# A selective scan (Mamba) rebuilt: scan input in PSUM, channel blocks outside the states, the second batch element prepared between the scans of the first

### What does this kernel compute?

```python
H, E, N, R, K, B, L = 128, 256, 16, 64, 4, 2, 1024
hs = _layernorm(hidden_states, ln_w, ln_b)
proj = hs @ in_proj_w + in_proj_b
x, gate = jnp.split(proj, [E], axis=-1)
x = jax.nn.silu(_causal_dw_conv(x, conv_w, conv_b))
dbc = jnp.einsum('ble,ep->blp', x, x_proj_w)
dt_r, Bm, Cm = jnp.split(dbc, [R, R + N], axis=-1)
dt = jax.nn.softplus(jnp.einsum('blr,re->ble', dt_r, dt_proj_w) + dt_proj_b)
A = -jnp.exp(A_log)
def step(h, inp):                       # over the 1024 tokens
    x_t, dt_t, B_t, C_t = inp
    dA = jnp.exp(dt_t[..., None] * A)
    h = dA * h + dt_t[..., None] * B_t[:, None, :] * x_t[..., None]
    return (h, jnp.einsum('ben,bn->be', h, C_t))
y = ys + x * D                          # then gated and projected out
```

### What does the change do?

- One pass makes both norms: the mean of x, the centred x, and one variance v; the second norm's inverse root is taken from v directly, as Ln of v(1+eps)+eps^2. The first norm's value, which only the residual needs, is worked out beside the later steps.
- The preparation ahead of the first item is that of batch element 0 alone, and of its softplus that of channel block 0 alone. The rest, and all of batch element 1, is dealt out over the items: TensorE products by a table of items, one bank of PSUM for them; SiLU at item 17, the Sigmoids at items 8 and 32, three softplus chains (three steps of each on GpSimd, with the product dt*x) from items 1, 25 and 31.
- The order of the items is batch, channel block, state. The rows of B and C are spread for each item, so twice as often, and ScalarE copies C's row out of PSUM for each item.
- VectorE does multiplication and scan of one item, then of the next. The multiplication writes to a tile in PSUM (`u_ps`) and the scan reads it there, and the decay from SBUF; it writes the state to SBUF as before. Four states are held, where there were five.
- y of one channel block is held in PSUM; it is drained once for each block and batch element, in PSUM and from there to SBUF.
- In the other blocks only the counts of the shared norm events change.

The diff, cut to its core:

```diff
--- before.py
+++ after.py
...
-MB_ITEMS = BATCH * STATES * EB
+
+MB_ITEMS = BATCH * EB * STATES
+MB_EPS2 = EPS * EPS / (1.0 + EPS)
+MB_DECAYS, MB_STATES_HELD = 4, 4
+
+
+MB_X = [("x", eb, h) for eb in (1, 0) for h in range(2)]
+MB_PREP = (
+    MB_X + [("conv", 0, h) for h in range(2)] + [("rank", 0, h) for h in range(2)]
+    + [("dt", eb, h) for eb in range(EB) for h in range(2)] + [("gate", eb, h) for eb in range(EB) for h in range(2)],
+    MB_X + [("conv", eb, h) for eb in range(EB) for h in range(2)] + [("rank", 0, h) for h in range(2)]
+    + [("dt", eb, h) for eb in range(EB) for h in range(2)] + [("gate", eb, h) for eb in range(EB) for h in range(2)],
+)
+
+MB_TICKS = {
+    0: (0, None), 1: (1, None), 2: (2, None), 3: (3, None), 4: (4, (0, 1)), 5: (4, (2,)), 6: (4, (3,)),
+    7: (5, (0, 1)), 8: (5, (2,)), 9: (5, (3,)), 10: (6, (0, 1)), 11: (6, (2,)), 12: (6, (3,)),
+    13: (7, (0, 1)), 14: (7, (2,)), 15: (7, (3,)), 18: (8, None), 20: (9, None), 22: (10, None), 23: (11, None),
+    24: (12, None), 25: (13, None), 26: (14, None), 27: (15, None), 28: (16, None), 29: (17, None),
+}
+MB_SILU_TICK = 17
+MB_SOFTPLUS_TICK = {1: (0, 1), 25: (1, 0), 31: (1, 1)}
+MB_SIGMOID_TICK = {8: 0, 32: 1}
...
+    def product(b, p, taps=None):
+        kind, eb, h = MB_PREP[b][p]
+        ps = mb_bank(m, b, p)
+        before = (b, p - (1 if b else 4))
+        if b and p == 0:
+            before = 0, max(k for k in range(len(MB_PREP[0])) if k % 4 == 3)
+        if before[1] >= 0:
+            event, count = mb_emptied(*before)
+            pe.wait_ge(sem[event], count)
+        if kind in ("x", "gate"):
+            k = eb + (EB if kind == "gate" else 0)
+            pe.wait_ge(sem["mb_xn"], 2 * b + h + 1)
+            pe.eng.matmul(ps, c.in_w[:, k * P:(k + 1) * P], m.xn[:, COLS[2 * b + h]],
+                          start=True, stop=True).then_inc(sem[f"mb_{kind}"])
...
+    for p in range(len(MB_PREP[0])):
+        product(0, p)
+    spread_b(0)
+    for h in range(2):
+        spread_c(0, h)
+    for i in range(MB_ITEMS):
+        b, eb, n = mb_part(i)
+        if i + 1 < MB_ITEMS:
+            spread_c(i + 1, 0)
+        if i >= 2:
+            add_to_y(i - 2, 0)
+        if i in MB_TICKS:
+            product(1, *MB_TICKS[i])
+        if b == 1 and eb == 0 and n in (3, 5):
+            project_out(0, n // 4)
+        if i + 1 < MB_ITEMS:
+            spread_b(i + 1)
+            spread_c(i + 1, 1)
+        if i >= 2:
+            add_to_y(i - 2, 1)
...
+    def second_norm(ch):
+        logs = sem["mb_norm2_logs"]
+        act.wait_ge(sem["mb_var"], ch + 1)
+        act.eng.activation(m.inv2[ch], m.banks[4 + ch], ACT.Ln, bias=m.eps2[:, 0:1], scale=1.0 + EPS).then_inc(logs)
+        act.eng.activation(m.inv1[ch], m.banks[4 + ch], ACT.Ln, bias=c.eps[:, 0:1]).then_inc(sem["mb_norm1_ln"])
+        act.wait_ge(logs, 3 * ch + 1)
+        act.eng.activation(m.inv2[ch], m.inv2[ch], ACT.Exp, scale=-0.5).then_inc(logs)
+        act.wait_ge(logs, 3 * ch + 2)
+        act.eng.activation(m.sq2[ch], m.inv2[ch], ACT.Square, scale=(1.0 + EPS) ** 0.5).then_inc(logs)
...
+    def decay(i):
+        b, eb, n = mb_part(i)
+        act.wait_ge(sem["mb_dt"], b * EB + eb + 1)
+        act.wait_ge(sem["mb_start"], 1)
+        if i >= MB_DECAYS:
+            act.wait_ge(sem["mb_scan"], i - MB_DECAYS + 1)
+        else:
+            act.wait_ge(sem["x_residual"], 2 + i // 2 * 2)
+        act.eng.activation(m.d_a[i % MB_DECAYS], m.dt[b][:, eb, :], ACT.Exp,
+                           scale=m.neg_a[:, eb, n:n + 1]).then_inc(sem["mb_decay"])
...
+        if (p := mb_product_due(i, 1)) is not None:
...
+        if i + 1 < MB_ITEMS:
+            copy_c(i + 1, 0)
+        if i + 2 < MB_ITEMS:
+            decay(i + 2)
+        if i + 1 < MB_ITEMS:
+            copy_c(i + 1, 1)
+        if i == MB_SILU_TICK:
+            for n, (h, eb) in enumerate((h, eb) for h in range(2) for eb in range(EB)):
+                act.wait_ge(sem["mb_conv_out"], 4)
+                act.eng.activation(m.xs[1][:, eb, HALF[h]], m.xs[1][:, eb, HALF[h]], ACT.Silu).then_inc(sem["mb_xs"])
+            load_logs(act)
+        if i in MB_SIGMOID_TICK:
+            b = MB_SIGMOID_TICK[i]
+            act.wait_ge(sem["mb_gate_out"], 4 * b + 4)
+            act.eng.activation(m.gate[b][:], m.gate[b][:], ACT.Sigmoid).then_inc(sem["mb_sigmoid"])
+            load_logs(act)
...
+    def drain(b, eb):
+        dve.wait_ge(sem["mb_y"], STATES * (EB * b + eb + 1))
+        dve.eng.scalar_tensor_tensor(m.y_ps[:], m.xs[b][:, eb, :], c.d_skip[:, eb:eb + 1], m.y_ps[:],
+                                     ALU.mult, ALU.add).then_inc(sem["mb_skip"])
+        dve.wait_ge(sem["mb_skip"], EB * b + eb + 1)
+        dve.wait_ge(sem["mb_sigmoid"], b + 1)
+        dve.eng.tensor_tensor(m.dtx[b][:, eb, :], m.y_ps[:], m.gate[b][:, eb, :], ALU.mult).then_inc(sem["mb_gated"])
...
+    for i in range(MB_ITEMS):
+        b, eb, n = mb_part(i)
+        if i >= STATES:
+            dve.wait_ge(sem["mb_dtx"], b * EB + eb)
+        dve.wait_ge(sem["mb_b"], i + 1)
+        if i:
+            dve.wait_ge(sem["mb_scan"], i)
+        dve.eng.tensor_tensor(m.u_ps[:], m.dtx[b][:, eb, :], m.b_ps[:], ALU.mult).then_inc(sem["mb_input"])
+        if (p := mb_product_due(i, 1)) is not None and MB_PREP[1][p][0] == "rank":
+            rest_of_bc(1, p)
+        if i - 5 in MB_SOFTPLUS_TICK:
+            b1, eb1 = MB_SOFTPLUS_TICK[i - 5]
+            dt = m.dt[b1][:, eb1, :]
+            dve.wait_ge(sem["mb_soft"], 3 * (b1 * EB + eb1))
+            dve.eng.scalar_tensor_tensor(dt, dt, 0.0, m.log1p, ALU.max, ALU.add).then_inc(sem["mb_dt"])
+        if n == 2 and i > STATES:
+            drain(*mb_part(i - 3)[0:2])
+        if b == 1 and eb == 0 and n in (4, 6):
+            add_out(0, n // 6)
+        dve.wait_ge(sem["mb_decay"], i + 1)
+        dve.wait_ge(sem["mb_input"], i + 1)
+        if i >= MB_STATES_HELD:
+            dve.wait_ge(sem["mb_y"], i - MB_STATES_HELD + 1)
+        dve.eng.tensor_tensor_scan(m.state[i % MB_STATES_HELD], m.d_a[i % MB_DECAYS], m.u_ps[:], 0.0,
+                                   ALU.mult, ALU.add).then_inc(sem["mb_scan"])
+        if i == 0:
+            for ch in range(2, NCH):
+                first_norm(ch)
+    drain(BATCH - 1, EB - 1)
...
         pool.wait_ge(sem["mb_scan"], i + 1)
-        pool.wait_ge(sem["mb_c_out"], 2 * s + 2)
-        pool.eng.tensor_tensor(m.state[i % 5], m.state[i % 5], m.c_sb[s % 2], ALU.mult).then_inc(sem["mb_hc"])
+        pool.wait_ge(sem["mb_c_out"], 2 * i + 2)
+        pool.eng.tensor_tensor(m.state[i % MB_STATES_HELD], m.state[i % MB_STATES_HELD], m.c_sb[i % 3],
+                               ALU.mult).then_inc(sem["mb_hc"])
+        if i - 1 in MB_SOFTPLUS_TICK:
+            b, eb = MB_SOFTPLUS_TICK[i - 1]
+            g = b * EB + eb
+            pool.wait_ge(sem["mb_logs"], 3 * g + 2)
+            pool.wait_ge(sem["mb_dt"], g)
+            pool.eng.tensor_scalar(m.dtx[b][:, eb, :], m.e_neg, 1.0, -1.0, ALU.add, ALU.add).then_inc(soft)
...
+        work = sb("mb_work", [P, MB_DECAYS + MB_STATES_HELD, SEQ])
+        m.d_a = [work[:, i, :] for i in range(MB_DECAYS)]
+        m.state = [work[:, MB_DECAYS + i, :] for i in range(MB_STATES_HELD)]
+        m.inv1, m.sq1 = ([work[:, 2 * (ch // 2) + k, HALF[ch % 2]] for ch in range(NCH)] for k in range(2))
+        m.inv2, m.sq2 = ([work[:, MB_DECAYS + 2 * k + ch // 2, HALF[ch % 2]] for ch in range(NCH)] for k in range(2))
+        m.c_sb = [sb(f"mb_c{i}", [P, SEQ])[:] for i in range(3)]
+        m.e_neg, m.log1p = (sb(f"mb_{k}", [P, SEQ])[:] for k in ("e_neg", "log1p"))
+        tiles = [mem.enter_context(nc.psum_tensor(f"mb_{k}_ps", [P, 2 * CH], F32)) for k in ("y", "c", "b", "u")]
+        m.banks = [tile[:, HALF[h]] for tile in tiles for h in range(2)]
+        m.y_ps, _, m.b_ps, m.u_ps = tiles
+        m.c_ps = m.banks[2]
...
```

More of the change, by code:

```diff
@@ new lines, with mb_product_due, mb_part, mb_emptied @@
+MB_TICKS = {
[4 rows of a table added]
+}
+MB_SILU_TICK = 17
+MB_SOFTPLUS_TICK = {1: (0, 1), 25: (1, 0), 31: (1, 1)}
+MB_SIGMOID_TICK = {8: 0, 32: 1}
+def mb_product_due(i, lag=0):
+    p, taps = MB_TICKS.get(i - lag, (None, None))
+    return p if taps is None or TAPS - 1 in taps else None
+def mb_part(i):
+    be, n = divmod(i, STATES)
+    return (*divmod(be, EB), n)
+def mb_emptied(b, p):
+    kind, eb, h = MB_PREP[b][p]
+    if kind == "x":
+        return "mb_x_out", 4 * b + (1 - eb) * 2 + h + 1
+    if kind == "conv":
+        return ("mb_conv_out", eb * 2 + h + 1) if b else ("mb_xs", 2 * h + 1)
+    if kind == "rank":
+        return "mb_bc", 2 * b + h + 1
+    if kind == "dt":
+        return "mb_z_out", 4 * b + eb * 2 + h + 1
+    return "mb_gate_out", 4 * b + eb * 2 + h + 1
@@ L435, in mamba_pe, with mb_bank @@
+def mb_bank(m, b, p):
+    return m.banks[3] if b else m.banks[p % 4]
 def mamba_pe(c, m):
     pe, sem = c.pe, c.sem
[L437 to L459, removed]
@@ L497, in spread, with spread_b @@
+    def spread_b(i):
```

(167 more changed lines are left out.)

375 lines of the change are left out of this document (159 added, 216 removed).

### What does the profiler show before the change?

The page is one execution under the profiler, slowest core; times in us unless marked ns, Lnnn a source line. Parts: engine busy times, 40 slices in busy tenths (PEclk is TensorE's granted clock), DMA queues, the critical chain, the costliest instruction groups (busy, mean ns, idle before and its releaser), DMA issues. The chain is left out here.

```text
span 2218.4 us, 21568 instructions
## 1 busy us (share of the span) xinstructions
PE 1924.7 (87%) x7304; PEld 1313.7 (59%) x7304; DVE 1397.8 (63%) x2255; ACT 1038.9 (47%) x1437; POOL 1203.9 (54%) x624
## 2 busy tenths in 40 slices
PE   6998467576699798489999999999999999999589
PEld 4773123233377565367777777777777777775356
DVE  5326599799624666256666666666666666665376
ACT  4326633233232423346565655656556555553422
POOL 2340277577345244226666576665766657668344
PEclk8998787788799799699999999999999999999799
DMA  2000000000000100421313213132231322300100
GB/s 84 1 1 1 0 0 0 1 0 0 0 1 1 37 1 22 90 54 42 70 40 65 66 40 70 35 70 59 47 70 36 70 50 56 68 6 15 42 5 15
DMA packets 45758, 73.77 MB, mean 33 GB/s; under 512 B 26800, under 2 KB 28400, under 8 KB 45392
## 3 DMA queue, kind: packets, MB, share of 16 engines
q1 hardware_dynamic: 43584, 71.70, 14.0%
q10 hardware_dynamic: 2032, 0.69, 0.1%
q0 software_dynamic: 32, 0.00, 0.0%
HBM read 20.20 MB, written 1.18 MB: 10 GB/s over the span
## 5 line engine op out<-in xcount | busy, mean ns | idle before, releaser
L1679 POOL TENSOR_TENSOR at_e_lo<-at_e,at_e_hi 128x1024 fp32r<-128x1024 f32 x256 | 614.7, 2401 | 396.0 <-DVE at_e_hi L1652 394.4
L1507 ACT ACTIVATE at_e<-at_ps 128x1024 f32<-128x1024 f32 x256 | 263.1, 1028 | 315.9 <-PE at_ps L1414 315.9
L1499 ACT ACTIVATE at_ps<-at_ps,at_neg_diag 128x1024 f32<-128x1024 f32 x256 | 278.6, 1088 | 116.4 <-DVE at_neg_diag L1567 116.4
L1574 DVE TENSOR_REDUCE at_row_max<-at_ps 128x1 f32<-128x1024 f32 x256 | 311.1, 1215 | 16.3 <-PE at_ps L1393 13.6
L1567 DVE CUSTOM_DVE_ANT_0 at_junk_diag<-at_ps,ident 128x128 bf16<-128x128 f32 x256 | 74.5, 291 | 325.0 <-PE at_ps L1366 325.0
L727 POOL TENSOR_TENSOR mb_work<-mb_work 128x1024 f32<-128x1024 f32 x64 | 211.4, 3323 | 89.9 <-DVE mb_work L707 89.9
L1652 DVE CAST at_e_hi<-at_e 128x1024 fp32r<-128x1024 f32 x256 | 218.8, 855 | 30.4 <-ACT at_e L1507 30.1
L386 POOL TENSOR_TENSOR ffn_lo<-ffn_hid,ffn_hi 128x512 fp32r<-128x512 f32 x96 | 124.1, 1293 | 196.2 <-DVE ffn_hi L313 196.2
L707 DVE TENSOR_TENSOR_SCAN mb_work<-mb_work 128x1024 f32<-128x1024 f32 x64 | 206.0, 3257 | 0.0
L1364 PE MATMUL at_ps<-at_k,at_q 128*128 128x512 f32 x512 | 172.5, 419 | 16.2 <-DMA at_k<-at_qk_lo 14.1
L1393 PE MATMUL at_ps<-at_k,at_q 128*128 128x512 f32 x512 | 174.3, 422 | 11.7 <-DMA at_k<-at_mask_rows 9.7
(11 more groups left out here) (303 smaller groups left out, 3683.8 us busy)
## 6 DMA issues: line engine op xcount, KB each, us to landing
at_q<-at_qk_hi SPq DMA_DIRECT2D x64, 256.0 KB, 3.7
at_k<-at_qk_hi SPq DMA_DIRECT2D x32, 512.0 KB, 5.9
at_q<-at_qk_lo SPq DMA_DIRECT2D x32, 256.0 KB, 6.5
at_k<-at_qk_lo SPq DMA_DIRECT2D x32, 256.0 KB, 6.3
at_recips<-at_recip_row SPq DMA_DIRECT2D x32, 256.0 KB, 3.4
ffn_h_raw<-in_h SPq DMA_DIRECT2D x2, 1024.0 KB, 8.8
at_head_w_raw<-in_w_qkv SPq DMA_DIRECT2D x32, 64.0 KB, 4.2
x<-in_x SPq DMA_DIRECT2D x4, 256.0 KB, 4.7
```

The source lines that it names most:

```text
L1499: act.eng.activation(ps[:], ps[:], ACT.Exp, scale=SCALE, bias=m.small["neg_diag"][s][:, blk:blk + 1], accum_out=m.small["sums"][s][:, blk: ...
L1507: act.eng.activation(m.e[e % 2][:], slot("turned_scores", h, blk)[:], ACT.Exp, scale=SCALE).then_inc(sem["at_exp"])
L1574: dve.eng.tensor_reduce(m.small["row_max"][h % SLOTS][:, blk:blk + 1], slot("best", h, blk)[:], AX.X, ALU.max).then_inc(sem["at_best_out"])
L1679: pool.eng.tensor_tensor(m.e_lo[e % 3][:], m.e[e % 2][:], m.e_hi[e % 3][:].bitcast(F32), ALU.subtract).then_inc(sem["at_lo"])
```

### What were the times without the change?

| what | us |
|---|---|
| median of the runs | 2220.55 |
| the profiled execution, its own time | 2219.72 |
| its span in the profile | 2218.4 |
| first TensorE matmul of the Mamba block (first mean) | starts at 165.62 |
| first multiplication by B (item 0) | starts at 270.2 |
| last matmul that adds to y (item 63) | starts at 575.0 |
| busy in the whole span: PE, DVE, ACT, POOL | 1924.7, 1397.8, 1038.9, 1203.9 |
| TensorE's granted clock over the span | 0.925 of full speed |

### Faster or slower?

Run time went down by 2.7%.

The kernel after takes 2159.16 us, the median of 4 runs (2154.34 to 2168.88), beside 2220.81 us for the kernel before: a ratio of 0.9725, with a 95% interval of 0.969 to 0.9761. That is 61.65 us less where 99 us were forecast, and 1 us above the range. The profiled execution took 2159.68 us, its span is 2158.4 us.

A forecast was written before the change was run, and what follows sets the result against it. VectorE was taken to bound the items, with TensorE close. Savings of 40 us in the items, 57 in the preparation and 2 in the closing part, about 99 us, gave 2121 us, 2090 to 2158 us in 8 of 10 cases.

The forecast's parts named there:

- 99 us were forecast: Whole kernel: 40 us from the items, 57 from the preparation and 2 from the closing part, all on the path.
- The collision of scan and GpSimd ends with a PSUM input: In the items: with its input in PSUM the scan keeps to about 2.3 us and GpSimd to about 2.4 us.
- An item costs VectorE 3.6 us: In the items: multiplication and scan, 1.25 + 2.3 us, and gaps make 3.6 us; 64 items make 230 us.
- 20 us of other VectorE work in the items: In the items: drains, softplus, norm and output steps on VectorE add 20 us to the 230 us.
- 15 us for TensorE and ScalarE's stalls: In the items: TensorE and ScalarE's Sigmoid and SiLU stalls add 15 us.
- 265 were forecast: Sum for the items: 230 plus 20 plus 15 makes 265 us, where 305 us stood.
- 2.7 to 3.1 us an item: TensorE in the items: y at 1.75 us an item, with the doubled spreading some 2.7 to 3.1 us.
- roughly 100 dealt-out instructions of batch element 1, or 44 us: Early items: these dealt-out products, roughly 100 instructions or 44 us, make TensorE the limit there.
- the clock of 0.83: TensorE in the items: the granted clock that was 0.83, named beside 2.7 to 3.1 us an item.
- The preparation falls to about 47 us: Ahead of the items: one norm pass, half the products and copies, one softplus chain leave about 47 of 104.6 us.
- The closing part saves 2 us: Behind the items: the closing part saves perhaps 2 us.
- The rival, that the scan still collides and the time is about 2245 us: Scan collides despite PSUM input: item 1.25 + 4.4 us, items about 390 us, kernel about 2245 us; slower given 0.05.

The follow-up runs named there:

- run 16: No follow-up run: the words are part of "in a long run 16 of them took 7.03 us", where 16 counts fp32 matmul instructions on TensorE.

### Why the direction was right and the size wrong

The main cause of the measured gain of 61.65 us is the shorter preparation ahead of the first item: 48.4 us instead of 104.6 us. By the starts in the traces about 17 us of that come from the norms and about 39 us from the steps behind them, most of which were dealt out under the items; no run separates the two. The items are the long middle part with 64 scans, one for each state of each channel block and batch element; they took 304.9 us instead of 305.4 us, and the closing part gave 4.6 us. The PSUM input of the scan is worth 48 us of the kernel's time, 44 us of it in the items, and what else the change put there, TensorE work above all, used that up.

- **The collision of scan and GpSimd ends with a PSUM input: right.** All 64 scans took 2.273 to 2.290 us, where they had reached 4.475 us, and GpSimd's median multiplication fell from 3.783 to 2.364 us. With the product put back into SBUF, and the wait for a free state buffer with it, scans reached 4.479 us again and the kernel took 2207.18 us, 48 us more than after. The mean of a scan was 2.831 us in that run and 3.257 us before, so part of the collision had gone already without the PSUM input. The Trainium skill says in "SBUF — State Buffer", section "Who interferes with whom", that a VectorE instruction with two SBUF inputs contends with a GpSimd instruction that reads SBUF, and one with at most one SBUF input, outside the two-port modes, does not. By that rule, the trace agrees: the multiplication with one SBUF and one PSUM input took at most 1.221 us before and 1.230 us after.
- **An item costs VectorE 3.6 us: nearly right.** Where nothing else held it, it was 3.71 us: 1.23 and 2.29 us and two hand-overs of about 0.1 us. That is 7 us over 64 items.
- **20 us of other VectorE work in the items: right.** VectorE was busy 246.1 us there, of which 225.0 us are multiplications and scans; about 18 of the other 21 us lengthen the path.
- **15 us for TensorE and ScalarE's stalls: wrong, and this is the step that failed.** VectorE waited 42.1 us for TensorE, 39.2 us for spread rows of B and 2.9 us for y ahead of a drain. The sum is 64 x 3.71 = 237.4 us, 18 us of other VectorE work, these 42.1 us, 4.5 us ahead of the last drain and 3 us of small waits: 305 us where 265 were forecast.
  - Of the 42 us, 12.9 us are items at full clock that carry preparation work dealt out to TensorE, 4.28 us and more each. 5.2 us come behind the first Sigmoid: with both Sigmoids and the SiLU cut short that wait was 1.5 us. 3.1 us come behind the first drain of y, where the SiLU stands too; with the SiLU cut short they stayed. About 21 us lie in or behind stretches at half clock.
  - The prediction put TensorE at 2.7 to 3.1 us an item. By the starts in the trace it is 3.33 us at full clock: two fp32 matmul instructions that stand between other work take 0.95 to 1.05 us, where in a long run 16 of them took 7.03 us. It counted roughly 100 dealt-out instructions of batch element 1, or 44 us; the trace has 64. So the 15 us were too small although this part of their ground was too large, and no working led from one to the other.
  - It named the clock of 0.83 and put no price on it. At 3.33 of 3.71 us every fall to half clock makes TensorE the limit at once: items 1 to 3 took 5.8, 6.9 and 7.6 us in such a stretch, and with the first norm's late steps moved ahead of item 0 plain items in a late one took 6.31 us each.
  - It did not name that TensorE waits for each drain of y, since y of one channel block alone is held: 2.78, 2.01 and 3.82 us of idle time between the blocks.
- **The preparation falls to about 47 us: right,** it is 48.4 us. **The closing part saves 2 us:** it saved 4.6 us.
- **The rival, that the scan still collides and the time is about 2245 us, did not come.** The time was lost on the next engine instead.

The runs show both sides of TensorE's hold on the items. With about 0.46 us more of TensorE work an item, and nothing else changed, the kernel took 2175.3 us in four executions, 16 us more, at a clock over the items of 0.92, and 2216.20 and 2216.96 us in two others. With half of the matmuls for y left out, 1.0 us less an item, it took 2190.18 us, 31 us more than after: the clock over the items was 0.69 instead of 0.90, and an item took 5.06 us at half clock, where TensorE needed 3.1 us for it at full clock. With the first norm's late steps moved ahead of item 0 and ScalarE's Sigmoid and SiLU blocks cut short, two executions took 2138.36 and 2142.45 us at a mean clock of 0.952 and 0.951, and four took 2157.85 to 2163.70 us at 0.934 to 0.941.

What stays open is what makes the clock fall in one execution and not in another of the same program. The rows show only what TensorE did before. In the kernel after it idled 4.42 us up to 209.6 us, ran at 0.50 from 216 to 242 us and idled 5.38 us in between. The stretch at half clock from 386.7 to 400.3 us came behind an idle time of 3.28 us, spent on a copy of C's row that stood behind the second Sigmoid, and the one from 458.4 to 468.6 us began in the 3.82 us in which TensorE waited for the drain of y. The Trainium skill, in "TensorE: Matmul & The Clock Gate", section "HAM oscillation — how this bites in real kernels", describes a kernel in which waits between short bursts of matmuls let the clock fall again and again. These three stretches, with idle times of 3.28 to 5.38 us, agree with it. The run with half of the y matmuls left out shows another case: its clock fell at 419 us, after 27 us without an idle time above 0.85 us, and stayed at half for more than 110 us. Two things were not tried: a second bank for C's row, which would take ScalarE's copy out of TensorE's chain, and a second y in PSUM, which would take the drain out of it; both ask for room in PSUM beside the four tiles held now.

### What carries over to other kernels?

When a bottleneck is freed, price the next engine in that stage by the starts of its instructions, in the very mix that it will run, and at both clocks: here VectorE went to 3.71 us an item, TensorE stood at 3.33 us at full clock, and at 4.28 us where preparation was dealt out to it. Work moved under a loop is free only on an engine with room in that loop. Give a VectorE instruction at most one SBUF input where GpSimd reads SBUF beside it; for the scan that was worth 48 us here. And read a mean beside a median where every second instruction is slow.

### What was not expected of the hardware?

- Less work on TensorE made the kernel slower: 31 us for half of the y matmuls left out, with the granted clock at 0.50 for 110 us on end while TensorE was busy in 94 of them. The idle times behind ScalarE's copy grew with it, and which of the two lowered the clock is not shown.
- The spread between executions grew: 2154.34 to 2168.88 us after, 2219.81 to 2224.39 us before. With the first norm's late steps moved ahead of item 0 and the Sigmoids and the SiLU cut short it was 25 us, and with the spreads of C issued twice it was 44 us; in both the time went with the mean granted clock.
- The collision of scan and GpSimd was not of one size: with two scans in a row a scan took 3.257 us and GpSimd's multiplication 3.323 us on average; with multiplication and scan in turn and the input in SBUF it was 2.831 and 2.490 us, and with the input in PSUM 2.286 and 2.368 us.
